# Exponentials of the attention scores without a bias operand, behind a bound computed on the chip

**Trace summary.** The page is one execution under the profiler, slowest core; times in us unless marked ns, Lnnn a source line. Parts: engine busy times, 40 slices in busy tenths (PEclk is TensorE's granted clock), DMA queues, the critical chain, the costliest instruction groups (busy, mean ns, idle before and its releaser), DMA issues.

```text
span 2965.5 us, 31530 instructions; the slowest of 8 cores (2955.9 to 2965.5 us)
## 1 busy us (share of the span) xinstructions
PE 2255.3 (76%) x10592; PEld 840.3 (28%) x10592; DVE 539.5 (18%) x1309; ACT 2164.3 (73%) x2721; POOL 144.2 (5%) x201
## 2 busy tenths in 40 slices
PE   3876777867776878676767777776676599999997
PEld 1221111211121212111112121111111277777775
DVE  3113111121220112212111111110110212222221
ACT  0897999898989998898999889999999211111110
POOL 0000000000000000001000000000000001111100
PEclk9686675657675656675776657655555699999998
DMA  9999999999999999993000000030000278878773
GB/s 188 135 108 113 118 118 123 116 119 115 117 115 121 124 117 116 115 116 45 18 8 11 1 18 7 11 124 0 11 8 4 75 245 257 256 251 257 251 243 83
DMA packets 38163, 324.55 MB, mean 109 GB/s; under 512 B 8784, under 2 KB 9680, under 8 KB 25712
## 3 DMA queue, kind: packets, MB, share of 16 engines
q0 software_dynamic: 16224, 157.39, 45.7%
q1 hardware_dynamic: 21776, 165.05, 16.6%
HBM read 443.70 MB, written 159.73 MB: 203 GB/s over the span
## 4 chain that ended last, share of the span: by engine, by line
PE 41%; ACT 40%; issue 12%; DVE 5%; DMA 1%; DVEq 0%; SPq 0%; POOL 0%; ACTq 0%; POOLq 0%
ACT EA L520 20%; ACT EB L520 20%; PE PS L407 11%; PE PS L479 9%; PE PS L491 9%; PE PS L253 5%; PE PS L272 1%; PE PS L363 1%; PE PS L339 1%; DVE BN L568 1%; DVE AR L605 1%; PE PS L453 1%; DMA GM<-c_gm 1%; DVE AR L596 1%; PE PS L353 1%
## 5 line engine op out<-in xcount | busy, mean ns | idle before, releaser
L407 PE MATMUL PS<-AR 64*128 64x512 bf16 x4096 | 1124.4, 538 | 492.5 <-ACT EA L520 274.1
L520 ACT ACTIVATE EA<-PS,NEGD 128x1536 bf16<-128x1536 f32 (+1 forms) x640 | 1120.1, 1750 | 86.0 <-PE PS L407 83.8
L520 ACT ACTIVATE EB<-PS,NEGD 128x1536 bf16<-128x1536 f32 x640 | 1010.9, 1580 | 75.7 <-PE PS L407 75.0
L407 PEld LDWEIGHTS PS<-AR 64*128 64x128 bf16 x4096 | 172.9, 100 | 1221.2 <-issue 1218.1
L253 PE MATMUL PS<-XLT,WR 128*128 128x512 bf16 x768 | 307.6, 486 | 14.3 <-DVE VB L615 7.1
L532 ACT ACTIVATE AR<-PS,B1C 128x320 bf16<-128x320 f32 x128 | 67.5, 527 | 274.7 <-PE PS L479 274.7
L491 PE MATMUL PS<-AR,WR 128*128 128x320 bf16 x1664 | 229.9, 299 | 0.0
L479 PE MATMUL PS<-AR,WR 128*128 128x320 bf16 x1600 | 224.1, 301 | 1.0 <-DVE AR L742 1.0
L538 ACT ACTIVATE XR<-PS,B2C 128x320 f32<-128x320 f32 x32 | 16.9, 527 | 270.7 <-PE PS L491 270.7
L491 PEld LDWEIGHTS PS<-AR,WR 128*128 128x128 bf16 x1664 | 162.1, 98 | 62.0
L479 PEld LDWEIGHTS PS<-AR,WR 128*128 128x128 bf16 x1600 | 157.4, 98 | 62.5 <-issue 1.3
(11 more groups left out here) (93 smaller groups left out, 1093.8 us busy)
## 6 DMA issues: line engine op xcount, KB each, us to landing
w1b<-w1t POOLq DMA_DIRECT2D x64, 1024.0 KB, 19.4
w2b<-w2t POOLq DMA_DIRECT2D x64, 1024.0 KB
WR<-w2b SPq DMA_DIRECT2D x26, 2048.0 KB
WR<-w1b SPq DMA_DIRECT2D x25, 2048.0 KB
XA<-w1b SPq DMA_DIRECT2D x7, 2048.0 KB
XA<-w2b SPq DMA_DIRECT2D x6, 2048.0 KB
XA<-x SPq DMA_DIRECT2D x16, 512.0 KB, 53.4
XR<-x SPq DMA_DIRECT2D x16, 512.0 KB, 44.7
```

The costliest lines, as they stand in the source:

```text
L407: mm = e.matmul(PS[:, (n % 2) * 4 + i, :], kb[w % 2][hp:hp + 64, gb // 2, t0 * P:(t0 + 1) * P], QB[w % 2][hp:hp + 64, ga // 2, :], start=T ...
L520: e.activation(EO[n % 2][:, 0:size * 512], PS[:, b0:b0 + size, :].rearrange("p a b -> p (a b)"), AF.Exp, bias=NEGD[:, w % 2, t0, gb:gb + 1 ...
```

**Timings so far.**

| | before |
|---|---|
| time of the profiled execution | 2967.23 us |
| span of its slowest core | 2965.5 us |
| spans of all cores | 2955.9 to 2965.5 us |
| TensorE matmuls busy, share of the span | 2255.3 us, 76% |
| ScalarE busy | 2164.3 us, 73% |
| VectorE busy | 539.5 us, 18% |
| GpSimd busy | 144.2 us, 5% |
| exponentials (line 520), from the first to the last start | 73.4 to 2312.0 us |
| from 1400 to 2000 us: ScalarE / TensorE / VectorE busy | 568.11 / 442.25 / 92.19 us |
| from 2330 us on: ScalarE / TensorE / VectorE busy | 84.33 / 593.77 / 138.44 us |
| granted TensorE clock, 1400 to 2000 us / from 2330 us on | 0.66 / 0.96 |

**Reference program.**

```python
# x: (2, 8192, 1024), so n = 2, l = 8192; hid = 1024, heads = 16, d = 64
# Attention, on the layer norm of x:
scale = 1.0 / np.sqrt(hid)
Q = X_embed @ W_q + b_q;  K = X_embed @ W_k + b_k;  V = X_embed @ W_v + b_v
Q = (Q * scale).reshape(n, heads, l, d)      # a plain reshape: one "head" is 512 tokens
K = (K * scale).reshape(n, heads, l, d)      # with all their 1,024 features
V = V.reshape(n, heads, l, d)
scores = jnp.einsum('neax,nebx->neab', Q, K)
A = jax.nn.softmax(scores, axis=2)
diag = jnp.diagonal(A, axis1=2, axis2=3)     # only the diagonal is used
out = (diag[..., None] * V).reshape(n, l, hid) @ W_o + b_o
x = x + out
# Then, on the layer norm of the new x, 8 experts, one chosen for each token:
expert_idx = jnp.argmax(xf @ Wr.T + br, axis=-1)
h = relu(xf @ W1[e].T + b1[e]);  y = h @ W2[e].T + b2[e]
x = x + y[expert_idx]
```

**Modification.** Beside each eviction of Q, K and the half-swapped copy of K, VectorE takes the maximum of the absolute values over the 512 tokens. When a window's keys are done it reduces these to one number for each partition, TensorE multiplies and sums the two columns into one bound, and VectorE writes a flag: 1 where the bound is at most 60. ScalarE runs the first 18 rows of window 0 and the first 2 of each other window with the bias as before, then reads the flag into a register: at 1 it runs the rest of the window without a bias, and otherwise it leaves for a second copy of the code with the bias, which lies behind. The sums of the rows without a bias lack the factor exp(-s[b,b]), so ScalarE also makes numerators, exp(s[b,b]) for those rows and 1 for the others (16 columns in an instruction at most), and VectorE multiplies by them where it copied before.

```diff
+LIMIT = 60.0
+PLAIN = (18, 2, 2, 2)
...
         @blk.tensor
...
+            def bound(w):
+                b = bank()
+                e.wait_ge(vQK, w + 1)
+                e.matmul(PS[0:1, b, 0:1], QM1[:], KM1[:], start=True, stop=True).then_inc(pM, 1)
+                MARK["b", w] = kM
+                yield 1
             def key(w, c):
...
+                if c == DC:
+                    yield from pause(2)
+                    yield from bound(w)
...
         @blk.scalar
         def _(e):
+            def exps(w, r, less):
+                t0, gb = divmod(r, NG)
+                for i, size in enumerate(SLOTS[r % 2]):
+                    n = SPH * w + SPB * r + i
+                    b0 = (n % 2) * 4
+                    e.wait_ge(pSCR, n + 1)
+                    scores = PS[:, b0:b0 + size, :].rearrange("p a b -> p (a b)")
+                    if less:
+                        e.activation(EO[n % 2][:, 0:size * 512], scores, AF.Exp,
+                                     bias=NEGD[:, w % 2, t0, gb:gb + 1],
+                                     accum_out=ZC[:, w % 2, r, i:i + 1]).then_inc(aE, 1)
+                    else:
+                        e.activation(EO[n % 2][:, 0:size * 512], scores, AF.Exp,
+                                     accum_out=ZC[:, w % 2, r, i:i + 1]).then_inc(aE, 1)
+            def numerators(w, a, b, less):
+                e.activation(NUM[:, w % 2, :, :].rearrange("p t g -> p (t g)")[:, a:b],
+                             NEGD[:, w % 2, :, :].rearrange("p t g -> p (t g)")[:, a:b],
+                             AF.Exp, scale=0.0 if less else -1.0)
+            def begin(w):
+                for r in range(PLAIN[w]):
                     if r < NG and r % 2 == 0:
                         e.wait_ge(vM, MARK["d", w, r // 2])
+                    if r % NG == NG - 1 or r == PLAIN[w] - 1:
+                        numerators(w, r // NG * NG, r + 1, True)
+                    exps(w, r, True)
+            def rest(w, less):
+                for r in range(PLAIN[w], 64):
+                    if r == PLAIN[w] or r % NG == 0:
+                        numerators(w, r, (r // NG + 1) * NG, less)
+                    exps(w, r, less)
+            done, flat = e.alloc_register("done"), e.alloc_register("flat")
+            e.reg_mov(done, 0)
+            with ExitStack() as inner:
+                for w in range(NR):
+                    begin(w)
+                    e.wait_ge(vM, MARK["b", w])
+                    e.reg_load(flat, FLAT[0:1, w:w + 1])
+                    inner.enter_context(e.If_eq(flat, 1))
+                    rest(w, False)
+                    e.reg_mov(done, w + 1)
+            with e.If_lt(done, NR):
+                for w in range(NR):
+                    if w > 0:
+                        with e.If_lt(done, w):
+                            begin(w)
+                    with e.If_lt(done, w + 1):
+                        rest(w, True)
...
         @blk.vector
             def query(w, mc):
...
+                e.wait_ge(vM, kM)
+                e.reduce_max(QMX[:, w % 2, mc:mc + 1], QB[w % 2][:, mc, :], axis=AX,
+                             apply_absolute_value=True)
             def swap_k(w, c):
...
+                e.reduce_max(KMX[:, w % 2, 0, c:c + 1], KB[w % 2][:, c, :], axis=AX,
+                             apply_absolute_value=True)
+                e.wait_ge(vM, kM - 1)
+                e.reduce_max(KMX[:, w % 2, 1, c:c + 1], KS[w % 2][:, c, :], axis=AX,
+                             apply_absolute_value=True)
+            def bound(w):
+                step(e.reduce_max(QM1[:], QMX[:, w % 2, :], axis=AX))
+                e.reduce_max(KM1[:], KMX[:, w % 2, :, :].rearrange("p s c -> p (s c)"),
+                             axis=AX).then_inc(vQK, 1)
+                b = bank()
+                e.tensor_scalar(FLAT[0:1, w:w + 1], PS[0:1, b, 0:1], LIMIT, None,
+                                ALU.is_le).then_inc(vM, 1)
             def key(w, c):
...
+                if c == DC:
+                    bound(w)
             def tail(w, t, pw, q):
...
-                e.tensor_copy(DGT[:], ZS[:]).then_inc(vDG, 1)
+                e.tensor_tensor(DGT[:], ZS[:], NUM[:, w % 2, t, :], ALU.mult).then_inc(vDG, 1)
```

More of the change, by code:

```diff
@@ L120, in build_nc @@
         NEGD = S("NEGD", [P, 2, 4, NG], F32)
+        NUM = S("NUM", [P, 2, 4, NG], F32)
+        QMX = S("QMX", [P, 2, DC], F32); KMX = S("KMX", [P, 2, 2, DC], F32)
+        QM1 = S("QM1", [P, 1], F32); KM1 = S("KM1", [P, 1], F32)
+        FLAT = S("FLAT", [P, NR], I32)
         BN6 = S("BN6", [P, 2, 6], F32)
@@ L177, in build_nc @@
         pM = sem("pM"); vM = sem("vM")
+        vQK = sem("vQK")
         pSCR = sem("pSCR"); aE = sem("aE"); vPR = sem("vPR")
```

**Outcome.** Change in run time: -2.5%.

The changed kernel takes 2898.87 us (median of 5), against 2968.38 us. The other three took 2890.87, 2895.08 and 2898.87 us, and the ratio is 0.9754 of the time before, with a 95% interval of 0.974 to 0.9769, or 73 us less (2.5%).

What follows compares the result with a forecast made beforehand. ScalarE's 1,280 exponentials in turn were taken to pace the attention stage. 93 us saved, less a fifth, left 74; with 9 us added, 2,968 - 74 + 9 = 2,903, stated as 2,900 us, range 2,865 to 2,976.

Steps and rivals of the forecast that it cites:

- The shorter exponentials: Attention stage, ScalarE: dropping the bias operand from 1,160 of 1,280 exponentials saves 93 us in all.
- the other two terms: A fifth of the saving lost to TensorE's refill, leaving 74 us, and additions on ScalarE of 9 us.
- the 0.08 us: Saving taken for each exponential without bias on ScalarE, chosen between nothing and 0.15 us of fixed time.
- the fifth: Share of the 93 us lost as TensorE must refill faster and its other bursts already hold ScalarE up; 74 us left.
- The strongest counter-case: Bias fetched under the previous accumulator read, spacing stays 1.51 us, only additions left: about 2,977 us; called "a real chance".
- The additions: On ScalarE: 20 numerator exponentials at 0.25 us, 5 us, and four flag reads with branches at 1 us each.
- VectorE's 96 maxima: Added maxima, with bound and matmul, fall beside the next projection, on an engine busy 18% of the span.

**Why the prediction was right.**

The kernel was forecast at 2,900 us and measured 2898.87 us, and the mechanism was the one forecast. The sum itself gave 2,903 us, 65 us less than before, where 73 us were measured by the ratio. The shorter exponentials were worth 8 us more than taken, and the other two terms came out within 1 us. That the time was hit to about 1 us is luck: the 0.08 us was a choice between bounds, no row gave the fifth, and three executions of the changed kernel alone lie between 2890.87 and 2898.87 us.

- **The main cause.** In the attention stage ScalarE takes 1,280 exponentials one after the other, and a per-partition bias operand, a pointer, costs each of them about 0.09 us of ScalarE's own time. Taking it from 1,160 of them brought the undisturbed distance of their starts from 1.515 to 1.427 us (1,536 elements) and from 1.945 to 1.86 us (2,048), 101 us in all. It is the operand and not what it points to: with the same kernel and a pointer to constant zeros, the distance was 1.52 us again and the time 2979.51 us. The prediction had taken 0.08 us and 93 us, inside bounds of 0 and 0.15 us from the time between an exponential's start and its accumulator read; the size was right within a tenth. The Trainium skill, page ScalarE: Activation LUTs, section What ACT_TABLE_LOAD costs, gives about 93 ns for each pointer operand, and the 88 ns here agree.
- **The strongest counter-case fell.** It said that the bias is fetched under the accumulator read before it, so that records shrink and the spacing stays at 1.51 us. Records shrank by 103 ns (1,580 to 1,477), and the spacing by 0.088 us as well: the operand's cost was not hidden under the read. The same page of the Trainium skill says that back-to-back ACTIVATEs overlap by about 93 ns, from which one could have taken that case. In these traces the records of neighbours overlap by 0.07 us with the bias (a record of 1.58 us, the next start after 1.51) and by 0.07 us without (1.50 and 1.43), so the overlap did not absorb the operand's cost.
- **A fifth given back to TensorE.** The prediction lost 19 of 93 us because TensorE must refill a half of PSUM sooner, while its bursts of projections already hold ScalarE up. Beyond the undisturbed distances the stretch had 187.7 us before and 214.9 after, 27 us more, of which the additions by themselves are 9 us; some 18 us remain, 18% of 101. The prediction's fifth had no working behind it, so its size was met partly by luck; its cause was tested. With the bias dropped and nothing at all added, 112 us of shorter exponentials became 91 us (the kernel took 87 us less, with an interval of 70 to 103). With score matmuls of half the columns, which refill sooner, the same edit brought 104.6 us (2901.54 to 2796.94), and the excess grew by 6 us instead of 21.
- **The additions.** Forecast 9 us, 5 for the numerators (20 small exponentials) and 4 for reading the four flags and branching; measured 9 us when the zero pointer took the gain away and left the additions alone (ratio 1.0031, 1.001 to 1.0051, or 3 to 15 us). The parts were sized wrongly and cancelled. A numerator instruction is recorded with 0.255 us but delays the next exponential by only 0.10 us, 2 us for all 20. A flag read with its branch costs 1.43 us in the timeline and not 1 us, because behind it stands a load of the activation table, 1,283 ns, that the prediction did not see. Without the branches these loads were gone and the exponentials' stretch was 5 us shorter, or 1.2 us for each of the four, with an uncertainty of half of that.
- **VectorE's 96 maxima.** The prediction had them beside the next projection at no cost. They are 65 us of added work (21.9, 21.6 and 21.6 us), and all additions together, theirs included, cost 9 us with the zero pointer, 8 us of which the flags and numerators on ScalarE account for (four times 1.43 and 20 times 0.10). So little is left for the maxima, but they were not removed alone, and the interval of 3 to 15 us leaves room for some us of theirs.

**What to carry to other kernels.**

Where one engine runs a long row of instructions back to back, price an operand by the distance between the starts of undisturbed neighbours and multiply by their number: 0.09 us of 1.51 us, over a thousand times, paid for a bound, a flag and a second copy of the code that cost a tenth of it. Then take off what the engine in front can't follow, here a fifth, and look for it in the waits that were there already. A branch on ScalarE is not only its jump: in this kernel a table load of 1.28 us stood behind it. Look for one, and keep branches few where ScalarE sets the pace.

**What the runs showed of the hardware that I had not expected.**

- A recorded duration is not a cost. In the kernel before with score matmuls of 256 columns instead of 512 the exponentials of 1,536 elements have a mean record of 1,663 ns, and some 1.87 us, against 1,580 ns in the kernel before, but they start 1.52 us apart in both. In a stretch without waits for TensorE the records grow (before: 1.54 us at its beginning, 1.65 us some 20 exponentials later) while the spacing stands still.
- The granted clock followed TensorE's work down. With the same 256 columns, in the stretch from 1400 to 2000 us (busy us of each engine, clock, share of DMA, GB/s):

```profile
1400.00:2000.00 600.00, 358.42 (x1613) 108.86 (x1613) 85.22 (x226) 583.61 (x725) 4.76 (x5) 0.54 0.07 24
```

  TensorE is busy 358 of 600 us at a mean granted clock of 0.54, near the lower of its levels (1.2 of 2.4 GHz), where the kernel before was busy 442 us at 0.66. A score matmul is recorded in this stretch with a median of 392 ns instead of 602 ns, so halving the columns did not halve it, and ScalarE's waits for score matmuls fell all the same, from 159 to 107 us.
- The table is loaded anew behind each branch although the same function, Exp, stood before it and after it: four loads of 1,283 ns behind the four flag branches, a fifth at the first activation of the experts behind the last one, and none of the five where the branches were left out. The traces do not show what puts the loads there. By the Trainium skill, page ScalarE: Activation LUTs, section What ACT_TABLE_LOAD costs, a load takes about 1,283 ns, which these traces show to the nanosecond. The same section of the Trainium skill gives another 1,380 ns or so of drain for a switch to a different set. No such drain is seen at these junctions, where Exp follows Exp: they cost 1.53 us with the load and the numerators in it.
